# Even rows of a graph layer: shift over scale added, then rectified and scaled in one operation, with a row of -1e30 for nodes that take none

## The edit

The table of even rows gets one more row, filled with -1e30. Nodes that take no even row get the index of that row, by five operations on the 128x98 indices. The groups are then normed in two operations, relu(z + shift/scale) * scale, in place of three, relu(z * scale + shift) * take; `take_z` is no longer used there. Shift over scale is made by a reciprocal and a product on one column. Before, the three operations stood behind scans 0, 1 and 2 of a turn; now the two stand behind scans 0 and 2.

```diff
-        even_table = dram("even_table", [EP // 2, HID])
+        even_table = dram("even_table", [EP // 2 + 1, HID])
...
+        none_row = big[0:1, NP - HID:NP]
...
+                sp.dma_start(even_table[EP // 2:EP // 2 + 1, :], none_row).then_inc(s_zero, 16)
...
-                sp.wait_ge(s_zero, 32)
+                sp.wait_ge(s_zero, 48)
...
+                nc.vector.memset(none_row, -BIG)
...
+                V(nc.vector.tensor_copy(tmp_n[:, :], ends_i[:, 0:NC]))
+                V(nc.vector.tensor_scalar(tmp_n[:, :], tmp_n[:, :], -float(EP // 2), None, ALU.add))
+                V(nc.vector.tensor_tensor(tmp_n[:, :], tmp_n[:, :], take_z[:, :], ALU.mult))
+                V(nc.vector.tensor_scalar(tmp_n[:, :], tmp_n[:, :], float(EP // 2), None, ALU.add))
+                V(nc.vector.tensor_copy(ends_i[:, 0:NC], tmp_n[:, :]))
...
-                nc.vector.tensor_scalar(diag[:, 1, :], ident[:, :], shift, None, ALU.mult).then_inc(s_diag, 1)
+                V(nc.vector.reciprocal(norm[:, 6:7], scale))
+                V(nc.vector.tensor_tensor(norm[:, 6:7], norm[:, 6:7], shift, ALU.mult))
+                nc.vector.tensor_scalar(diag[:, 1, :], ident[:, :], norm[:, 6:7], None, ALU.mult).then_inc(s_diag, 1)
...
                     if k == 0:
                         dve.wait_ge(s_even, 16 * NC)
-                        V(nc.vector.tensor_tensor(z_part, z_part, along(0), ALU.mult))
-                    elif k == 1:
                         V(nc.vector.tensor_tensor(z_part, z_part, along(1), ALU.add))
                     else:
-                        nc.vector.scalar_tensor_tensor(z_part, z_part, 0.0, wide(take_z[:, here], G, P),
+                        nc.vector.scalar_tensor_tensor(z_part, z_part, 0.0, along(0),
                                                        ALU.max, ALU.mult).then_inc(s_evens, 1)
...
-                        if more and k < 3:
+                        if more and k % 2 == 0:
                             normed(t, k)
```

More of the change, by code:

```diff
@@ L972, in store_rows @@
             sp.wait_ge(s_zrc[b], t + 1)
-            sp.dma_start(even_table.rearrange("(c p k) d -> c p (k d)", p=P, k=J // 2)[c], z_rows[b]).then_inc(s_zrs[b], 16)
+            sp.dma_start(even_table[0:EP // 2, :].rearrange("(c p k) d -> c p (k d)", p=P, k=J // 2)[c], z_rows[b]).then_inc(s_zrs[b], 16)
         def load_z(sp, c, k):
@@ L1619, in turn @@
                     if more:
-                        dve_steps.enter(t, 2)
+                        dve_steps.enter(t, 1)
                     for k in ks:
@@ L1631, in _ @@
                     turn(t, range(4))
-                dve_steps.base += dve_steps.k - (TURNS - NG) * 2
+                dve_steps.base += dve_steps.k - (TURNS - NG)
                 dve_steps.k = 0
```

## The computation

```
h   = relu(layernorm(x))                       # 12500 x 64
e   = concat(h[src], edge_attr)                # 200000 x 128
z   = e @ W1a + b1a                            # 200000 x 128
r   = relu(bn(z))      # = relu(z * scale + shift), scale and shift from mean, variance, g1a, be1a
agg = segment_sum(r @ W2a + b2a, dst)          # 12500 x 128
x   = x + mlp(concat(h, agg))
```

## Where the time went without the edit

| | |
|---|---|
| measured time | 4691.09 us (4690.51 to 4691.64, 3 runs) |
| profiled execution | 4689.54 us, span 4687.6 us |
| busy share of the span | PE 60%, DVE 48%, ACT 35%, POOL 71% |
| second pass before the normed turns, 4250 to 4340 us (90 us) | DVE busy 72.51 us, ACT 62.76 us, 404 GB/s |
| normed turns, 4342 to 4433 us (91 us) | DVE busy 84.10 us, ACT 58.89 us, 361 GB/s |
| one scan (L1597), 128x1024 f32 | 2.34 us |
| one pair sum (L1590), 128x1024 f32 | 1.23 us |
| operation on one column beside the scale (L1005, L1006) | 0.16 us |
| last operation of the second pass's scans | starts at 4597.3 us |
| largest entry of the chain that ended last | DMA z_rows_d<-work, 6% of the span |

### Profiler output for the unedited kernel

The page is one execution under the profiler, slowest core; times in us unless marked ns, Lnnn a source line. Parts: engine busy times, 40 slices in busy tenths (PEclk is TensorE's granted clock), DMA queues, the critical chain, the costliest instruction groups (busy, mean ns, idle before and its releaser), DMA issues. The chain is left out here.

```text
span 4687.6 us, 51223 instructions
## 1 busy us (share of the span) xinstructions
PE 2832.4 (60%) x13018; PEld 1817.8 (39%) x13018; DVE 2255.9 (48%) x6973; ACT 1647.8 (35%) x3259; POOL 3349.3 (71%) x3445
## 2 busy tenths in 40 slices
PE   4444344444434444412888888888888888876668
PEld 3444333344433333411444333333333333333336
DVE  6666666666666666654212222221122222268996
ACT  4223333322233332222433333333333333346664
POOL 3777777777777777766777777777777777766553
PEclk7666666666666666655998988888888888865556
DMA  3222222222222122234555454444445444479994
GB/s 84 62 54 54 54 54 50 54 54 54 54 54 54 50 54 54 54 53 116 145 147 151 138 134 131 130 128 128 134 134 134 134 129 129 126 264 406 363 370 151
DMA packets 444678, 565.54 MB, mean 121 GB/s; under 512 B 308877, under 2 KB 325832, under 8 KB 419181
## 3 DMA queue, kind: packets, MB, share of 16 engines
q1 hardware_dynamic: 323548, 445.21, 29.3%
q0 software_dynamic: 120800, 120.01, 12.7%
q10 hardware_dynamic: 304, 0.03, 0.0%
HBM read 289.85 MB, written 275.14 MB: 121 GB/s over the span
## 5 line engine op out<-in xcount | busy, mean ns | idle before, releaser
L277 POOL DMA_INDIRECT work<-node_table,idx x1568 | 1485.9, 948 | 538.4 <-issue 465.0
L277 POOL DMA_INDIRECT big<-h_table,idx x1568 | 1479.5, 944 | 494.8 <-issue 474.9
L710 PE MATMUL banks<-tgt_n,big 128*128 128x98 f32 x3136 | 620.1, 389 | 899.2 <-ACT big L575 899.2
L1304 DVE BATCH_NORM_STATS2 work<-banks 128x512 f32 (+1 forms) x392 | 273.7, 699 | 1431.2 <-PE banks L1142 1431.2
L710 PEld LDWEIGHTS banks<-tgt_n,big 128*128 128x128 f32 x3136 | 603.7, 300 | 916.2 <-ACT big L575 916.2
L1234 ACT COPY big<-banks 128x512 f32<-128x512 f32 x392 | 403.4, 1029 | 900.4 <-PE banks L1146 898.6
L1142 PE MATMUL banks<-big,w1a 128*128 128x512 f32 x784 | 503.9, 730 | 39.6 <-ACT big L1229 37.3
L581 ACT ACTIVATE expo<-expd 128x32 f32<-128x32 f32 x98 | 22.5, 229 | 1366.0 <-DVE expd L647 1366.0
L659 DVE SCALAR_TENSOR_TENSOR work<-work,expo 128x65 f32<-128x65 f32 x1568 | 453.6, 289 | 74.9 <-ACT work L586 1.7
L1145 PE MATMUL banks<-big,w1a 128*128 128x512 f32 x784 | 458.5, 670 | 0.0
L1133 PE MATMUL banks<-ident,big 128*128 128x128 f32 x1568 | 274.6, 333 | 288.4 <-DMA big<-h_table,idx 287.6
(11 more groups left out here) (248 smaller groups left out, 3060.1 us busy)
## 6 DMA issues: line engine op xcount, KB each, us to landing
z_rows_d<-big SPq DMA_DIRECT2D x98, 1024.0 KB, 4.1
big<-z_rows_d SPq DMA_DIRECT2D x98, 1024.0 KB
att_sums<-work SPq DMA_DIRECT2D x98, 528.0 KB
even_table<-work SPq DMA_DIRECT2D x98, 512.0 KB
z_rows_d<-work SPq DMA_DIRECT2D x98, 512.0 KB, 7.1
big<-in_edge_attr_dram SPq DMA_DIRECT2D x97, 512.0 KB
work<-node_table,idx POOLq DMA_INDIRECT x1568
big<-h_table,idx POOLq DMA_INDIRECT x1568
```

The costliest lines, as they stand in the source:

```text
L277: nc.gpsimd.indirect_dma_start(tile, None, table_, bass.IndirectOffsetOnAxis(ap=idx[b][:, i:i + 1], axis=0)).then_inc(signal, 16)
L710: last = nc.tensor.matmul(scores_of(j), hot_t[:, j * P:(j + 1) * P], tgt_n[:, :], start=True, stop=True)
L1304: nc.vector.bn_stats(bn[:, n(q)], bank[2 + q % 2][:, :]).then_inc(s_zb[b], 1)
```

## Measured

Slower: a run takes 0.92% more time than it did.

The changed kernel takes 4733.33 us (median of 4 runs, 4732.80 to 4737.91) against 4691.36 us for the kernel before beside it: 42.0 us slower, ratio 1.0092 with a 95% interval of 1.0079 to 1.0105. The prediction was 4686 us, so both the time and the direction were missed.

What follows compares the result with a forecast made beforehand. The last pass was taken as bound by VectorE, DMA and ScalarE at almost one pace, with waits running through store landings. 4691.1 - 5.5 (gain in normed turns) + 0.5 (added work) = 4686 us, range 4676 to 4692.

Steps and rivals of the forecast that it cites:

- The bound: Last pass, fourteen normed turns: VectorE, DMA and ScalarE nearly level, so removing at most 17.8 us of VectorE gains 1 to 9, likeliest 5.5.
- The DMA floor of a turn: Last pass: the least time DMA needs for a four-chunk normed turn, estimated at 17.5 to 18.1 us, against 18.16 now.
- The added small work: Two one-column operations before the scale's broadcast (about 0.4 us), five index operations before the edge pass, one tiny store: 0.5 us in all.
- the strongest way to a slower kernel: Gathers of the same table row queue and land after VectorE wants them at 4342.7, stalling the pass: about 4705 us, chance 0.06.

## Afterwards

### Why the prediction was wrong

**The main cause.** The changed kernel is 42.0 us slower because 6356 of its 12544 gathered even rows read one and the same 512 bytes of memory. With this redirection alone, and the old three operations, the kernel took 4731.59 us against 4690.92; with the two operations alone, and no redirection, 4690.94. With the whole change and the row held in 8 copies it took 4692.35, and with 128 copies 4692.34, so it is the repeated address and not the value, the longer table or the place. While the gathers run, one of their packets holds its DMA engine for 0.284 us and not 0.087, so they take 42.6% of the 16 engines' time and not 12.0%. The pass over the chunks shares these engines and had 90.0% of their time before; it kept 57.0% and moved 20.80 MB in the 100 us from 4210 to 4310 us, before 36.31. Its first normed turn came at 4389.6 us, not 4342.7, and 3.5 us of this came back later.

The Trainium skill, DMA: Bandwidth & Descriptors, in the section on queues, rings and completion order, says that each DMA engine takes turns between the queues it has work for and drains a whole packet of one before it switches. By that rule a slow read of one queue keeps another queue's work waiting. The traces agree: with every node sent to the one row, when both queues had work waiting, the gathers' queue moved 1645 packets in 100 us and the pass's 1641, one for one, though the gathers' took 71.8% of the time and the pass's 27.2%.

**The bound.** It was said that in the last turns VectorE, DMA and ScalarE go at almost one pace, so that 17.8 us taken off VectorE would bring 1 to 9 us, likeliest 5.5. That VectorE doesn't set the pace alone was right; the size of the gain was too high. With the two operations alone the kernel stayed level (0.9999, 0.9990 to 1.0009, so a gain of 5 us at most). A turn took 18.12 us against 18.16, VectorE's waits for ScalarE rose from 15.8 to 29.5 us, and ScalarE's waits for loads stayed at 87. The DMA floor of a turn had been put at 17.5 to 18.1 us, and its middle was used. The 18.12 us would put it at the upper end, but with the redirection alone, and all three operations, turns went at 17.76 us. So 18.1 us is no fixed floor, and what sets the pace of these turns stays open.

**The added small work.** 0.5 us had been counted for the small operations. The two on one column moved the broadcast by 0.4 us (the copy of the scale row starts at 4168.25 us, before at 4167.88), but the first scan started at 4171.3 us in both, so here they cost nothing. The forms with copies also stayed within their intervals of the kernel before, with the five operations on the indices in them.

**The step that failed.** Nothing was put into the sum for the gathers' own reads: the change of their addresses was treated as free, without a reason. Number, bytes and issue times did stay nearly the same; what changed was how long their packets hold the engines. The repeated row was named as the strongest way to a slower kernel, with a chance of 0.06 and 4705 us, but by another path: that the gathers land after VectorE wants them. They did not. The last is issued at 4303.6 us, none took over 10.5 us to land, and VectorE wants them at 4389.6 us. The time left before VectorE wants them, 4342.7 - 4312.3 = 30.4 us from the last issue in the kernel before, was slack of the gathers, and the damage went to the loads and stores beside them. The rows already said that this pass is held by the landing of stores, with 404 GB/s moving; a cost on the shared engines had to be read against that, not against the gathers' deadline.

**What comes back.** After the late start a turn takes 17.89 us and not 18.16, which gives back 3.5 us over 13 turns. It isn't the saved operation: with the one row and all three operations a turn took 17.76 us. Nor is it the late start alone: with every node on the one row the normed turns began at 4486.4 us and took 18.30 us each. Why turns are a little quicker in some of these kernels stays open.

### What to carry to other kernels

Ask of every indirect gather how often each address is read, beside how many rows and bytes it moves: a default row that half of the indices share can slow everything on the DMA engines, though the gathers themselves are in time. Spread such a row over a few copies, chosen for instance by partition (2 kept the time within its interval here, though the pass still moved 34.34 MB and not 36.31 in the same 100 us; with 8 no loss was left in the trace either), or let the unneeded reads go where they went. And work taken off an engine that waits only a little for DMA is worth only what the rest of the turn allows, here nothing that could be measured.

### What the runs showed of the hardware

One 512-byte row of device memory, read again and again by gathers over 16 DMA engines beside the pass, gave 33.8 GB/s, one read in about 15 ns. In the same 100 us of the kernel before, loads, stores and gathers together moved 409 GB/s. At this rate the gathers held 71.8% of the engines' time, the pass beside them fell from 36.31 to 8.97 MB in 100 us, and a gather took 45.1 us to land (median), not 6.1. The two queues moved packet for packet meanwhile, 1645 against 1641. No run had the gathers without the pass, so what the row gives then is not shown.

The cost isn't in proportion: at some 37% of that rate on each of two rows (an estimate, from half of the gathered reads going to the -1e30 row) it didn't show in the time (4698.43 us against 4695.92), at some 74% on one row it was 42.0 us, and with all of the reads on it 132.8 us. Two rows of 512 bytes side by side were enough to part the crowd: a packet of the gathers took 0.104 us, against 0.284 with one row and 0.087 with none. What inside the memory serves a row one read at a time, if that is what it does, no run here shows.
